# Decoder layer on eight cores: PSUM banks bound use by use, Silu on ScalarE for half of the batches, and a new order on every engine

## What was changed

- Banks: seven PSUM banks carry the work, and a use may sit in any of them, by a written-out list; a wait names the bank of the use. The eighth bank takes only the warm-up products, which wait for no bank.
- Feed-forward of batches 2 and 3: ScalarE computes Silu in one operation (`ffn_swish`) and the separate product on VectorE or GpSimd (`ffn_silu`) is gone. For batches 0 and 1 Tanh and the product stay. The scale constants follow, since that product gave twice the Silu.
- Gates: both halves are projected into one bank, and Tanh and product are one operation each of 512 columns instead of two of 256.
- Loads: x of batch 0, early constants, gate and value weights, the rest of x in one transfer, and then the B and C weights.
- The last apply of batch 3 is on ScalarE, as for the other batches. 53 `keep_warm` products instead of 70.
- All five engines get new lists of calls. Semaphores of the attention chain are grouped in `Chain` objects; each step still takes both tiles.

```diff
-        self.number = {use: k + 1 for k, use in enumerate(uses)}
-        self.fill_number = {use: k + 1 for k, use in enumerate(use for use in uses if use[0] != "Y")}
+        self.number = {use: sum(u[0] != "WARM" for u in uses[:k]) + 1 for k, use in enumerate(uses)}
+        self.fill_number = {use: k + 1 for k, use in enumerate(use for use in uses if use[0] not in ("Y", "WARM"))}
 
     def turn(self, pe, use):
 
-        pe.wait_ge(self.read, self.number[use] - 1)
+        if self.number[use] > 1:
+            pe.wait_ge(self.read, self.number[use] - 1)
+
+    def after(self, eng, use, here=None):
+
+        if here is not self:
+            eng.wait_ge(self.read, self.number[use])
 
     def wait(self, eng, use):
...
         bank_uses = {
-            "A": [("XT", 0), ("XT", 3)] + [(use, n) for n in batches for use in ("VAL0", "VAL1", "GATE0", "GATE1", "VT")]
-                 + [("H2", 2), ("H2", 3)],
-            "P0": [("XT", 1)] + [("PAIR", n, k) for n in batches for k in range(0, HH, 2)] + [("H0", 2), ("H0", 3)],
-            "P1": [("XT", 2)] + [("PAIR", n, k) for n in batches for k in range(1, HH, 2)] + [("H1", 2), ("H1", 3)],
-            "DEC": [("G", 0)] + [("UNIT", n, s) for n in batches for s in range(S)] + [(use, N - 1) for use in ("XQ",) + late_d],
-            "M": [("G", 1)] + [("UNIT", n, s) for n in batches for s in range(S)] + [("H3", 3)],
-            "Y": [("G", 2)] + [("Y", n) for n in batches] + [(use, N - 1) for use in late_c],
-            "C": [("G", 3), ("WP", 0), ("WP", 1)] + [(use, j) for j in range(2) for use in ("K", "VW")]
-                 + [(use, c) for c in range(N - 1) for use in late_c] + [("WARM", 0)],
-            "D": [("DT", 0), ("CUM", 0), ("CT", 0)]
-                 + [(use, d) for d in range(N - 1) for use in
-                    ("XQ",) + (("H0", "H1", "H2", "H3") if d < 2 else ("H3",)) + late_d],
+            "A": [("XT", 0), ("XT", 3), ("XT", 1), ("PAIR", 0, 3), ("CUM", 0), ("M", 0, 3), ("VAL1", 1), ("GATE", 1),
+                 ("M", 1, 0), ("DEC", 1, 2), ("PAIR", 2, 0), ("PAIR", 2, 7), ("GATE", 2), ("M", 2, 0), ("H3", 0), ("EW", 1),
+                 ("DEC", 3, 2), ("SCALE", 0), ("VV", 3), ("EW", 2), ("O", 3), ("XQ", 3), ("SCALE", 2)],
...
+            "P1": [("VAL1", 0), ("G", 3), ("PAIR", 0, 2), ("K", 0), ("M", 0, 2), ("VW", 1), ("ACC", 0), ("PAIR", 1, 7),
+                 ("EW", 0), ("DEC", 1, 3), ("VAL1", 2), ("PAIR", 2, 6), ("H0", 0), ("M", 2, 1), ("VAL1", 3), ("PAIR", 3, 7),
+                 ("DEC", 3, 3), ("Y", 3), ("DOWN", 0), ("H3", 1), ("SCALE", 1), ("H1", 2), ("MAX", 2), ("DOWN", 3)],
...
+        idle_bank = ctx.enter_context(nc.psum_tensor("pIdle", [128, 512], F32))
...
-            load_x(0)
+            load_x(mine(0), first_loaded)
             load(early_s[:, :], early, early_loaded)
+            load(wvg[:, :, :], w_vg, vg_loaded)
+            load_x(slice(NT, TILES), rest_loaded)
             load_heads(0)
-            load(wvg[:, :, :], w_vg, vg_loaded)
-            load_x(1)
-            load_x(2)
-            load_x(3)
             load_heads(1)
             load(bf_s[:, :], bf, bf_loaded)
...
-            def gate_tanh(n, j):
-                bank = bank_of[f"GATE{j}", n]
-                bank.wait(act, (f"GATE{j}", n))
+            def gate_tanh(n):
+                bank = bank_of["GATE", n]
+                bank.wait(act, ("GATE", n))
                 if n >= 2:
                     act.wait_ge(Yg_ready.sem, Yg_ready.at(n - 2))
-                act.activation(gT[n % 2][:, j, :], bank.t[:, 0:W], ACT.Tanh, scale=0.5).then_inc(g_tanh.sem, 1)
+                act.activation(flat(gT[n % 2][:, :, :]), bank.t[:, :], ACT.Tanh, scale=0.5).then_inc(g_tanh.sem, 1)
 
...
+            def ffn_swish(d, c):
+                if c == POOL_BLOCK:
+                    act.wait_ge(f_taps.sem, f_taps.at(d))
+                else:
+                    bank = bank_of[f"H{c}", d]
+                    act.wait_ge(bank.read, bank.number[f"H{c}", d])
+                act.wait_ge(qi_ready[c].sem, qi_ready[c].at(d - 2))
+                act.activation(u[d % 2][:, c, :], flat(fa[:, c, :, :]), ACT.Silu).then_inc(u_ready[c].sem, 1)
...
             rms_squares(0)
+            early_exps()
             norm_weight(0)
-            early_exps()
+            projections_high()
             rms_squares(1)
+            rms_squares(3)
             rms_squares(2)
-            rms_squares(3)
+            conv_bias(0, 0)
...
-            ffn_tanh(2, 3)
-            ffn_tanh(2, 2)
-            ffn_tanh(2, 0)
-            ffn_tanh(2, 1)
+            ffn_swish(2, 2)
+            hidden_abs(2, 2)
+            ffn_bias(2, 3)
+            ffn_swish(2, 0)
             hidden_abs(2, 0)
+            ffn_swish(2, 1)
             copy_xq_hi(3)
             hidden_abs(2, 1)
+            ffn_swish(2, 3)
             hidden_abs(2, 3)
...
+            last_apply(1)
             last_apply(0)
-            last_apply(1)
             last_apply(2)
+            last_apply(3)
...
-            def gate_silu(n, j):
-                bank = bank_of[f"GATE{j}", n]
-                dve.wait_ge(g_tanh.sem, g_tanh.at(n, j + 1))
-                bank.done(dve.scalar_tensor_tensor(gT[n % 2][:, j, :], gT[n % 2][:, j, :], 1.0, bank.t[:, 0:W],
-                                                   ALU.add, ALU.mult))
+            def gate_silu(n):
+                bank = bank_of["GATE", n]
+                dve.wait_ge(g_tanh.sem, g_tanh.at(n))
+                gates = flat(gT[n % 2][:, :, :])
...
-            def last_apply(d):
-
-                dve.wait_ge(rs3_ready.sem, rs3_ready.at(d))
-                for t in range(NT):
-                    last = dve.tensor_scalar(x_s[:, NT * d + t, :], r3[d % 2][:, t, :], mv_d[d % 2][:, t, 0:1], rs_d[d % 2][:, t:t + 1],
-                                             ALU.subtract, ALU.mult)
-                last.then_inc(last_ready, 1)
-
...
-            def warm(use, count):
-                bank = bank_of[use]
-                bank.turn(pe, use)
+            def warm(count):
+
                 for _ in range(count):
-                    pe.matmul(bank.t[:, :], warm_src[:, 0:1].broadcast_to([128, 128]), warm_src[:, 0:1].broadcast_to([128, 512]),
+                    pe.matmul(idle_bank[:, :], warm_src[:, 0:1].broadcast_to([128, 128]), warm_src[:, 0:1].broadcast_to([128, 512]),
                               start=True, stop=True)
 
             def warm_start():
                 pe.wait_ge(warm_set, 1)
-                warm(("G", 3), 12)
+                warm(12)
 
             def keep_warm(k):
 
-                warm(("WARM", 0), 1)
+                warm(1)
...
-            def project(n, use, k):
-                bank = bank_of[use, n]
+            def project(n, j):
+                bank = bank_of[f"VAL{j}", n]
                 pe.wait_ge(vg_ready, 1)
-                pe.wait_ge(xn_split.sem, xn_split.at(n))
-                bank.turn(pe, (use, n))
-                bank.fill(split_product(bank.t[:, 0:W], wvg_hi[:, k, :], wvg_lo[:, k, :], xn_hi[n][:, :], xn_lo[n][:, :]))
+                pe.wait_ge(xn_split[n], 1)
+                bank.turn(pe, (f"VAL{j}", n))
+                bank.fill(split_product(bank.t[:, 0:W], wvg_hi[:, j, :], wvg_lo[:, j, :], xn_hi[n][:, :], xn_lo[n][:, :]))
+
+            def project_gates(n):
+                bank = bank_of["GATE", n]
+                pe.wait_ge(vg_ready, 1)
+                pe.wait_ge(xn_split[n], 1)
+                bank.turn(pe, ("GATE", n))
+                for j in range(JJ):
+                    last = split_product(bank.t[:, W * j:W * j + W], wvg_hi[:, JJ + j, :], wvg_lo[:, JJ + j, :], xn_hi[n][:, :], xn_lo[n][:, :])
+                bank.fill(last)
 
             def head_pair(n, k):
 
                 bank, b = bank_of["PAIR", n, k], k // 2
...
+            x_transposed(0)
             warm_start()
-            x_transposed(0)
+            project(0, 0)
+            project(0, 1)
+            project_gates(0)
+            head_products(0)
             head_products(1)
-            head_products(0)
+            x_transposed(2)
+            x_transposed(3)
             x_transposed(1)
-            x_transposed(2)
             head_pair(0, 0)
             head_products(2)
-            x_transposed(3)
             head_products(3)
             head_pair(0, 1)
-            project(0, "VAL0", 0)
             project_dt()
+            head_pair(0, 2)
             weight_products()
             head_pair(0, 3)
-            head_pair(0, 2)
             bias_products()
-            project(0, "VAL1", 1)
+            head_pair(0, 7)
+            head_pair(0, 6)
+            head_pair(0, 5)
+            keep_warm(0)
+            cum_sums()
+            keep_warm(1)
+            keep_warm(2)
             head_pair(0, 4)
-            head_pair(0, 5)
             keys(0)
-            head_pair(0, 6)
-            cum_sums()
-            head_pair(0, 7)
-            context_values(0)
-            head_pair(1, 0)
             cum_transposed()
```

(129 more changed lines are left out.)

1203 lines of the change are left out of this document (574 added, 629 removed), and 7 rows, old and new, of the table bank_uses.

## The program it belongs to

```python
# 1. state-space attention, 16 heads of 16 channels, state of 128
xn   = rmsnorm(x); proj = xn @ w_in.T          # val, gate, B (16x128), C (16x128), dt
val  = silu(causal_conv4(val) + conv_b)
cum  = cumsum(softplus(dt + dt_bias) * -exp(A_log))
M    = (C @ B.T) * exp(cum_l - cum_m) * tril   # per head
out  = ((M @ val + D_skip * val) * silu(gate)) @ w_out.T
reads = gated linear memory over out;  out = out + 0.5 * reads @ w_read.T
x1   = layernorm(x + (x + out))
# 2. cross attention to the context, masked keys
x2   = layernorm(x1 + layernorm(softmax(q(x1) @ k(ctx).T + mask) @ v(ctx) @ Wo))
# 3. quantised feed-forward, 128 -> 512 -> 128
h    = act_quant(x2) @ weight_quant(w1).T
u    = silu(depthwise_conv3(h) + conv_b)
x3   = layernorm(x2 + act_quant(u) @ weight_quant(w2).T)
```

## Where the time went without the edit

| what | value |
| --- | --- |
| median of 3 runs | 161.48 us (160.19 to 161.79) |
| profiled execution | 161.26 us, span 159.5 us (slowest core) |
| other cores, span | 155.4 to 157.1 us |
| TensorE busy | 137.3 us (86%) |
| VectorE busy | 103.9 us (65%) |
| ScalarE busy | 97.3 us (61%) |
| GpSimd busy | 60.8 us (38%) |
| chain that ended last | PE 51%, DVE 28%, issue 5%, ACT 5%, DMA 5% |

### One profiled run, no edit

One profiled execution on the slowest core, in us unless ns is written; L12 is line 12 of the kernel. 1 busy time (PEld: TensorE's weight loads), 2 busy tenths in 40 slices (PEclk: granted clock), 3 DMA queues, 4 the chain that ended last, 5 costly groups with the idle time before them and its releaser, 6 DMA issues.

```text
span 159.5 us, 3625 instructions; the slowest of 8 cores (155.4 to 159.5 us)
## 1 busy us (share of the span) xinstructions
PE 137.3 (86%) x1306; PEld 97.4 (61%) x1306; DVE 103.9 (65%) x342; ACT 97.3 (61%) x251; POOL 60.8 (38%) x104
## 2 busy tenths in 40 slices
PE   7537899999999999999999999999877778688740
PEld 2236799976856897877879676656653445253310
DVE  0102606338316626269946999998859999999991
ACT  4206627599565674767798898426694425688402
POOL 2324900093500355722266223622624434608222
PEclk9965568799999999999999999999999999999995
DMA  4989980000000000000000000000000000000001
GB/s 107 216 162 276 347 345 4 0 6 0 4 0 4 2 0 4 0 0 6 0 4 0 0 6 0 4 2 0 4 0 0 4 0 2 0 0 2 33 33 66
DMA packets 2565, 6.55 MB, mean 41 GB/s; under 512 B 290, under 2 KB 1442, under 8 KB 2420
## 3 DMA queue, kind: packets, MB, share of 16 engines
q1 hardware_dynamic: 2548, 6.33, 13.9%
HBM read 5.81 MB, written 0.52 MB: 40 GB/s over the span
## 4 chain that ended last, share of the span: by engine, by line
PE 51%; DVE 28%; issue 5%; ACT 5%; DMA 5%; POOL 2%; SPq 1%; POOLq 0%; DVEq 0%; ACTq 0%
PE pM L1673 7%; PE pP L1557 5%; DMA P<-in_wb 5%; PE pP L1558 5%; PE pP L1559 5%; DVE fa L1167 3%; DVE u L1215 3%; PE pDEC L1663 3%; DVE qi L1231 2%; DVE st_c L1069 2%; PE pA L1686 2%; PE pDEC L1661 2%; DVE hm L1189 2%; DVE ML L1038 1%; PE pY L1699 1%
## 5 line engine op out<-in xcount | busy, mean ns | idle before, releaser
L1539 PE MATMUL pC<-warm_src 128*128 128x512 bf16 x82 | 22.3, 416 | 1.7 <-DVE warm_src L939 0.9
L624 ACT ACTIVATE P<-pP 128x512 f32<-128x512 f32 x32 | 18.6, 598 | 8.3 <-PE pP L1559 8.0
L1557 PE MATMUL pP<-xn_hi,G_hi 128*128 128x256 f32 x64 | 20.7, 323 | 0.4 <-ACT P L624 0.4
L1558 PE MATMUL pP<-xn_lo,G_hi 128*128 128x256 f32 x64 | 18.7, 292 | 0.0
L1559 PE MATMUL pP<-xn_hi,G_lo 128*128 128x256 f32 x64 | 18.5, 290 | 0.0
L1673 PE MATMUL pM<-P,xnT 128*64 128x512 f32 x64 | 17.2, 612 | 0.2
L633 ACT ACTIVATE Lm<-pDEC 128x512 f32<-128x512 f32 x16 | 9.6, 599 | 8.9 <-PE pDEC L1663 8.8
L1539 PEld LDWEIGHTS pC<-warm_src 128*128 128x128 bf16 x82 | 8.3, 105 | 10.6 <-issue 2.8
L1038 DVE TENSOR_TENSOR ML<-pM,Lm 128x512 f32<-128x512 f32 x16 | 10.9, 680 | 5.6 <-PE pM L1673 5.6
L1557 PEld LDWEIGHTS pP<-xn_hi,G_hi 128*128 128x128 f32 x64 | 13.1, 204 | 2.3 <-issue 2.2
L1558 PEld LDWEIGHTS pP<-xn_lo,G_hi 128*128 128x128 f32 x64 | 13.1, 204 | 0.0
(11 more groups left out here) (282 smaller groups left out, 373.3 us busy)
## 6 DMA issues: line engine op xcount, KB each, us to landing
later_s<-in_later SPq DMA_DIRECT2D x1, 1417.5 KB, 13.7
P<-in_wc SPq DMA_DIRECT2D x2, 512.0 KB, 8.1
P<-in_wb SPq DMA_DIRECT2D x2, 512.0 KB, 9.8
bf_s<-in_bf SPq DMA_DIRECT2D x1, 544.0 KB, 12.4
x_s<-in_x SPq DMA_DIRECT2D x4, 128.0 KB, 9.3
ctxT<-in_ctx_t SPq DMA_DIRECT2D x1, 512.0 KB, 13.9
out_x<-x_s SPq DMA_DIRECT2D x4, 128.0 KB, 1.8
wvg<-in_w_vg SPq DMA_DIRECT2D x1, 256.0 KB, 8.9
```

The source lines that it names most:

```text
L624: last = act.activation(P[n % 2][:, 2 * k:2 * k + 2, :], bank.t[:, :].rearrange("p (h l) -> p h l", h=2), ACT.Copy)
L1539: pe.matmul(bank.t[:, :], warm_src[:, 0:1].broadcast_to([128, 128]), warm_src[:, 0:1].broadcast_to([128, 512]), start=True, stop=True)
L1557: pe.matmul(dst, w_hi, x_hi, start=True, stop=False)
L1558: pe.matmul(dst, w_hi, x_lo, start=False, stop=False)
```

## A guess before measuring

The prediction took TensorE at full clock (32 to 100 us), then VectorE's chain in the tail (from 110 us), to set the time. It summed 161.5 - 1.7 - 1.5 - 1.0 = 157.3 us, between 153.5 and 161.0.

## Timing with the edit

Run time went up by 4.4%.

The changed kernel takes 168.66 us (median of 4 runs, 168.47 to 168.87) and the kernel before 161.63 us (4 runs, 160.19 to 163.36). The ratio is 1.044, with a 95% interval of 1.0265 to 1.0614. The predicted 157.3 us and its range of 153.5 to 161.0 us are missed by far.

The account below looks back on a forecast made before the run.

Parts of the forecast that it names:

- The full stretch keeps its clock of 1.00: From 32 to 100 us: TensorE busy 67.60 of 68 us at full clock before; its staying so was left unstated.
- The clock may rise sooner at the start: At the start, clock 0.50 from 11 to 20 us before: warm-up products moved into the weight wait may raise it sooner.
- The start and the full stretch give 1.5 us, and idle time of VectorE 1 us: Start reordering, with 1.4 us of work moved forward, counted 1.5 us; free banks and earlier attention save 1 us VectorE idling.
- The tail gains 1.7 us: From 110 us: six VectorE gate products removed save about 2.2 us; the last apply on ScalarE adds 0.5 us.
- The strongest way to the other side: Batches 0 and 1 work, about 5 us VectorE, deferred into the tail, weights later: 163 us; slower by over 1%: 0.12.
- Silu on ScalarE takes Tanh's place at one operation for one: In the tail: one Silu per block replaces Tanh; ScalarE, busy only 26.84 of 48 us, has room.

## Review

### Why the prediction was wrong

**The main cause.** The changed kernel is slower because TensorE's granted clock falls from 1.00 to 0.81 on one or more pairs of cores and stays there for the rest of the full stretch, the 70 us or so from the first scores product to the last skip sum in which TensorE hardly ever idles. In the profiled execution of the changed kernel the fall came between 21 and 23 us on all eight cores. In nine of ten executions at least one pair fell, 19 pairs of 40. In the first five executions a core that fell took 165.0 us at the median and one that did not 150.85 us, and the time is that of the slowest. The one execution without a fallen pair took 153.03 us, against about 161 us of the kernel before. The kernel before falls too, but in five pairs of 124 and five executions of 31.

**What sets it off.** The start of the changed kernel has to do with it, but what in the start is shown only in part. With eight of the twelve early projection products of batch 0 left out, the kernel took 155.24 us (0.9653 of before, 0.959 to 0.9715), and no pair of 16 fell, beside six of 20 of the changed kernel on the same chip. But with six of the twelve moved behind the fall, on another chip, nine pairs of 24 still fell (167.91 to 169.2 us). So less early TensorE work helped in the one case and not in the other, and the step between them is two products, about 0.24 us at full clock, and a chip. In the kernel before, with the warm-up behind the first transposes and the first head products (products of the B and C weights) doubled, five pairs of 24 fell; the plain kernel before on that chip had 2 of 44. That points the same way, but three executions of six beside two of 11 is thin.

Several things are ruled out as needed or enough. A full clock from the start alone brings no fall: the kernel before with its warm-up behind the first transposes took 160.42 us (ratio 1.0003), and none of 40 pairs fell. The warm-up is not needed: the changed kernel without it ran its projections at half rate and still took 167.04 to 167.61 us. VectorE's full convolution taps are not needed: with them cut to one token it took 168.27 us, and every execution had a fallen pair. Not settled is how much the transfers of the load phase (the first 24 us or so, in which the weights arrive at 250 to 400 GB/s per core) add. With the late ones held, three pairs of 20 fell, and the profiled execution had 0 GB/s from 16 to 20 us and no fallen core. Why one pair falls and the next does not is not seen in the rows.

**Step by step:**

- *The full stretch keeps its clock of 1.00, so that the time is 161.5 us less the savings.* This is the step that failed. It was never stated as an assumption, because the trace of before showed 1.00 on all cores for 68 us of almost unbroken TensorE work. The full stretch of the changed kernel takes 70.0 us on core 4 at 1.00, and 81.4 us (33.4 to 114.8 us) at 0.81; the tail behind it adds 1.9 us more. It is less than 70.0 divided by 0.81, as the products do not lengthen by the full ratio: a scores product takes 592 ns at the median on core 4 at 1.00, and 700 ns at 0.81.
- *The clock may rise sooner at the start.* It did: the early projection products, which begin at 11.3 to 12.8 us, stand 0.12 us apart on all cores, where core 1 of the kernel before had 0.21 us until 22 us. That core was not typical, though: four others of the kernel before (0, 2, 5 and 7) were at 1.00 by 16 us. The rise was counted as a gain alone, and the rows ahead gave no reason to fear a fall.
- *The start and the full stretch give 1.5 us, and idle time of VectorE 1 us.* Where the clock held, in one profiled execution of each kernel, the first scores product came 1.5 us earlier on core 4 (34.7 to 33.2 us), and the stretch behind it shrank by 4.5 us, from 74.5 to 70.0 us. The place was right and the sum of 2.5 us too small: 6.0 us were gained. Part of the 4.5 us is work put off, as the next point tells.
- *The tail gains 1.7 us.* This step failed too, though it is not what made the kernel slower: at a held clock the tail lost 0.6 us (47.3 to 47.9 us). In it VectorE's group of gate products, the ones that Silu replaces, went from nine (3.6 us) to three (1.1 us), and the last apply (0.6 us) left VectorE, 3.1 us in all. But VectorE's busy time there rose by 1.1 us, from 40.95 to 42.05 us, so about 4.2 us of other work came in behind the last skip sum: rounding, scaling, sums and memory of earlier batches.
- *The strongest way to the other side: about 5 us of work deferred behind the last skip sum, 163 us.* The deferral came in the execution in which the clock held, at about 4.2 us, and was outweighed by the 6.0 us ahead of it. It is not why the kernel is slower.
- *Silu on ScalarE takes Tanh's place at one operation for one.* Right for the operations: 413 ns for the eight Tanh and 414 ns for the eight Silu. The prediction left out that the first Silu brings one ACT_TABLE_LOAD more than in the kernel before (four and not three), 1.28 us of ScalarE at 128.1 us on core 4. It cost little if anything: VectorE's waits for other engines in the tail came to 1.4 us there, and to 3.3 us in the kernel before.

Without the fall the prediction would have been too cautious: 153.03 us measured against 157.3 predicted, just below its range of 153.5 to 161.0 us. The Trainium skill, page "TensorE: Matmul & The Clock Gate", section "Seeing it yourself", would budget 1.95 GHz for sustained dense work on all cores. By that rule the kernel before should have been at 0.81 too, and its trace differs, with all eight cores at 1.00 from 32 to 100 us. That page of the Trainium skill has the limiter act on a whole die; the runs here differ, as pairs of cores fell while their die's other pair kept 1.00. The measurement decides in both.

### What to carry to other kernels

Read the granted clock of every core before anything else, and with a third level in mind: in no trace here did a core at 0.81 come back to 1.00, in the full stretch or in the tail. When a change alters what TensorE does at the start, look whether the clock of the stretch behind it still holds, in several executions, since one profile can show either. Compare counts of rare falls on one chip only: here one chip had them on cores 4 to 7 in 21 cases of 22. And when an experiment moves work away from an event, check in its trace on which side of the event the work landed. And when a list of work is reordered, count what was pushed behind the last join as well as what was taken out: here 3.1 us saved in the tail met 4.2 us pushed into it.

### What the runs showed of the hardware that was not expected

- The clock of 0.81 is taken by pairs of neighbouring cores (0 and 1, 2 and 3, 4 and 5, 6 and 7). In no execution was one core of a pair at 0.81 and the other not.
- Where a trace caught it, the fall came in the load phase, at 17 to 24 us, and 0.81 was then held through 68 us or more of steady work. In every trace the cores that were not at 0.81 by 24 us never went there, and were at 1.00 from 41 us to the end of the full stretch.
- It can come in a microsecond in which a core's TensorE was busy for 0.09 us (17 to 18 us on core 4 with the convolution taps cut short), while its neighbour was busy throughout.
- It is a matter of frequency, and here it cost 11 us or more. In the kernel before with a later warm-up and doubled first head products, the unfallen executions took 158.87 to 162.17 us and the fallen ones 173.26 to 176.58 us.
- Which pairs fall differs by chip. On one chip all 21 fallen pairs of the changed kernel and its variants lay on cores 4 to 7, and the one of the kernel before on cores 0 and 1; on another chip all 16 fallen pairs of three kernels lay on cores 0 to 5.
- The clock in the rows can read 1.00 at the start of a span while TensorE runs at half rate. Without any warm-up products the projections of 12 us stood 0.21 us apart and those of 18 us 0.12 us, both under a clock of 1.00. The distance between equal products decides.
